# Keys and values of a token fetched from a table in DRAM instead of selected by matmuls

## What was changed

Keys and values are projected in f32 and each batch's rows are stored to a table in DRAM. A table row holds, for one segment number, the keys and values of all four offsets (8 KB); the store writes every projected row four times, each time one table row further down. GpSimd then fetches, for each tile, one table row per token with an indirect DMA (128 rows of 8 KB, 1 MB) into one of 8 slots in SBUF. VectorE's product reads the keys there. GpSimd weighs the values in place, and its two additions go: TensorE multiplies each of the four weighed products with the identity and accumulates them in PSUM, so it turns and sums at once. One-hot matrices, table halves, their scale and ScalarE's copies of values go too. The loads of inputs are reordered between the stores of the tables, the first-norm statistics of the first batch move to VectorE, and PSUM banks are divided anew.

```diff
-    U = LKV + KW - 1
-    UE = U + KW - 1
+    KR = 96
+    TS = KR + KW - 1
+    NS = 8
...
-        onehot = a_r.put("onehot", [UE, KW, NT * P], BF16)
-        kvtab = a_r.put("kvtab", [U, NB, 2, 2 * D], F16)
+        kv = a_r.put("kv", [P, NS, KW, 2, D], F32)
...
+        kv_rows = [nc.dram_tensor(f"kv_rows{b}", (TS, KW * 2 * D), F32, kind="Internal").ap() for b in range(NB)]
...
+        def table_at(b):
+
+            return bass.AP(tensor=kv_rows[b].tensor, offset=0,
+                           ap=[[KW * 2 * D, KR], [(KW + 1) * 2 * D, KW], [1, 2 * D]])
...
+            def store_table(b):
+
+                if b == 0:
+                    sp.wait_ge(s_edges, 16 * NB)
+                sp.wait_ge(s_kvrow, b + 1)
+                sp.dma_start(table_at(b), kvrow[:, b, :].unsqueeze(1).broadcast_to([KR, KW, 2 * D])).then_inc(s_table[b], 16)
+
+            def load_x(b):
+                sp.dma_start(xres[:, TB * b:TB * (b + 1), :], x_d[b]).then_inc(s_x[b], 16)
+
+            store_table(0)
+            sp.wait_ge(*fetched(0))
             sp.dma_start(wo_ld[:], w_o.rearrange("(c p) d -> p c d", p=P)).then_inc(s_wo, 16)
+            load_x(1)
+            sp.wait_ge(*fetched(3))
+            store_table(1)
             sp.dma_start(win_ld[:], w_in.rearrange("(c p) f -> p c f", p=P)).then_inc(s_win, 16)
-            for b in range(1, NB):
-                sp.dma_start(xres[:, TB * b:TB * (b + 1), :], x_d[b]).then_inc(s_x[b], 16)
+            load_x(2)
+            store_table(2)
+            sp.wait_ge(*fetched(6))
             sp.dma_start(wout_ld[:], w_out.rearrange("(c p) d -> p c d", p=P)).then_inc(s_wout, 16)
-            for b in range(1, NB):
-                sp.wait_ge(s_oh, b + 2)
-                at = slice(b * LQ, (b + 1) * LQ)
-                for off in range(1, KW):
-                    sp.dma_start(onehot[0:U, off, at], onehot[off:U + off, 0, at]).then_inc(s_shifted[b], 16)
+            load_x(3)
+            store_table(3)
...
+            def fetch(u):
+
+                if u == 0:
+                    pool.wait_ge(s_row, 1)
+                if u % (TB // 2) == 0:
+                    pool.wait_ge(s_table[u // (TB // 2)], 16)
+                if u >= NS // 2:
+                    pool.wait_ge(s_oTp, u - NS // 2 + 1)
+                for n in range(2 * u, 2 * u + 2):
+                    pool.indirect_dma_start(kv[:, n % NS].rearrange("p o s d -> p (o s d)"), None, kv_rows[u // (TB // 2)],
+                                            bass.IndirectOffsetOnAxis(row[:, n:n + 1], 0)).then_inc(fetched(n)[0], 16)
+
             def weigh_pair(u, k):
 
                 nt = 2 if u < NP - 1 else 1
-                v = vsel[k][:, 0:nt]
-                pool.wait_ge(s_vc2, 2 * u + nt)
+                at = 2 * u % NS
+                for t in range(nt):
+                    pool.wait_ge(*fetched(2 * u + t))
                 pool.wait_ge(s_p, u + 1)
-                v3 = v.rearrange("p t o (h d) -> p (t o h) d", h=H)
-                pool.tensor_tensor(v3, v3, pr[k][:, 0:nt].rearrange("p t o h -> p (t o h)").unsqueeze(2)
-                                   .broadcast_to([P, nt * KW * H, HD]), ALU.mult).then_inc(s_pv, 1)
-                pool.wait_ge(s_pv, u + 1)
-                pool.tensor_tensor(v[:, :, 0:2, :], v[:, :, 0:2, :], v[:, :, 2:4, :], ALU.add).then_inc(s_pv2, 1)
-                pool.wait_ge(s_pv2, u + 1)
-                if first(u, 2):
-                    pool.wait_ge(s_oTp, u - 1)
-                pool.tensor_tensor(o[k][:, 0:nt, :], v[:, :, 0, :], v[:, :, 1, :], ALU.add).then_inc(s_o, 1)
+                v4 = kv[:, at:at + nt, :, 1, :].rearrange("p t o (h d) -> p (t o) h d", h=H)
+                pool.tensor_tensor(v4, v4, pr[k][:, 0:nt].rearrange("p t o h -> p (t o) h").unsqueeze(3)
+                                   .broadcast_to([P, nt * KW, H, HD]), ALU.mult).then_inc(s_pv, 1)
...
-            def copy_v(u, t):
-                n = 2 * u + t
-                act.wait_ge(s_vp, n + 1)
-                if first(u, 2):
-                    act.wait_ge(s_o, u - 1)
-                act.activation(vsel[u % 2][:, t].rearrange("p o d -> p (o d)"), ps_v[:], ACT.Copy,
-                               scale=kvs[:, 1, u // (TB // 2):u // (TB // 2) + 1]).then_inc(s_vc2, 1)
...
+            def sum_o(u, free, dst=ps_o):
+
+                pe.wait_ge(s_pv, u + 1)
+                if u == NP - 1:
+                    pe.wait_ge(s_lastpv, 1)
+                if free:
+                    pe.wait_ge(*free)
                 for t in range(2):
                     for c in range(C):
-                        mm = pe.transpose(dst[:, c * 2 * P + t * P:c * 2 * P + (t + 1) * P], o[k][:, t, c * P:(c + 1) * P], ident[:])
+                        for off in range(KW):
+                            mm = pe.matmul(dst[:, c * 2 * P + t * P:c * 2 * P + (t + 1) * P],
+                                           kv[:, (2 * u + t) % NS, off, 1, c * P:(c + 1) * P], ident[:],
+                                           start=(off == 0), stop=(off == KW - 1))
                 mm.then_inc(s_oTp, 1)
-            def gather(dst, col, u, t, done):
-
-                tile = 2 * u + t
-                b = u // (TB // 2)
-                for off in range(KW):
-                    for part in range(2):
-                        mm = pe.matmul(dst[:, off * D:(off + 1) * D],
-                                       onehot[0:U, off, bass.ds(tile * P, P)], kvtab[:, b, part, col:col + D],
-                                       start=(part == 0), stop=(part == 1))
-                mm.then_inc(done, 1)
...
-                dve.wait_ge(s_kp, n + 1)
-                dve.tensor_tensor(prod[t][:], ps_k[:].rearrange("p (o d) -> p o d", o=KW),
+                dve.wait_ge(*fetched(n))
+                dve.tensor_tensor(prod[t][:], kv[:, n % NS, :, 0, :],
                                   q[k][:, t, :].unsqueeze(1).broadcast_to([P, KW, D]), ALU.mult).then_inc(s_prod, 1)
 
...
-                dve.wait_ge(s_vp, 2 * NP)
+                n = 2 * u + 1
+                dve.wait_ge(*fetched(n))
                 dve.wait_ge(s_p, NP)
-                dve.scalar_tensor_tensor(out=prod[1][:].rearrange("p o (h d) -> p (o h) d", h=H),
-                                         in0=ps_v[:].rearrange("p (n d) -> p n d", d=HD), scalar=kvs[:, 1, NB - 1:NB],
-                                         in1=pr[k][:, 1].rearrange("p o h -> p (o h)").unsqueeze(2).broadcast_to([P, KW * H, HD]),
-                                         op0=ALU.mult, op1=ALU.mult).then_inc(s_lastpv, 1)
-                dve.wait_ge(s_lastpv, 1)
-                dve.wait_ge(s_oTp, u - 1)
-                dve.tensor_reduce(o[k][:, 1, :], prod[1][:].rearrange("p o d -> p d o"), AX.X, ALU.add).then_inc(s_olast, 1)
+                v3 = kv[:, n % NS, :, 1, :].rearrange("p o (h d) -> p o h d", h=H)
+                dve.tensor_tensor(v3, v3, pr[k][:, 1].unsqueeze(3).broadcast_to([P, KW, H, HD]),
+                                  ALU.mult).then_inc(s_lastpv, 1)
...
-            def first_onehot(b):
-
-                at = slice(b * LQ, (b + 1) * LQ)
-                dve.wait_ge(s_segp, b + 1)
-                dve.tensor_scalar(onehot[:, 0, at], seg_ps[b], jo[:, 0:1], None, ALU.is_equal).then_inc(s_oh, 1)
...
-            def kv_low(b):
-                dve.wait_ge(s_kvhi, b + 1)
-                t, c0 = kv_ap[b]
-                dve.scalar_tensor_tensor(out=kvtab[:, b, 1, :], in0=t[0:U, c0:c0 + 2 * D], scalar=kvs[0:U, 0, b:b + 1],
-                                         in1=kvtab[:, b, 0, :], op0=ALU.mult, op1=ALU.subtract).then_inc(s_kvlo, 1)
...
+            def first_kv_copy():
+                dve.wait_ge(s_kv, 1)
+                dve.tensor_copy(kvrow[:, 0, :], ps_kv[0:KR, :]).then_inc(s_kvrow, 1)
```

More of the change, by code:

```diff
@@ L125, in flamingo_kernel @@
         prod = pair("prod", [P, KW, D])
-        vsel = [a_r.put(f"vsel{i}", [P, 2, KW, D], F32) for i in range(2)]
-        o, oT, xn2 = pair("o", [P, 2, D]), pair("oT", [P, C, 2 * P]), pair("xn2", [P, 2, D])
+        oT, xn2 = pair("oT", [P, C, 2 * P]), pair("xn2", [P, 2, D])
         pr = pair("pr", [P, 2, KW, H])
@@ L132, in flamingo_kernel @@
         sum1, nmean1, ssq1 = a_r.put("sum1", [P, NT], F32), a_r.put("nmean1", [P, NT], F32), a_r.put("ssq1", [P, NT], F32)
-        unread = [a_r.put(f"unread{i}", [P, 2, D], BF16) for i in range(2)]
-        unread2 = a_r.put("unread2_", [P, 4, D], BF16)
         sum2, nmean2, ssq2 = pair("sum2_", [P, 2]), pair("nmean2_", [P, 2]), pair("ssq2_", [P, 2])
@@ L140, in flamingo_kernel @@
         wq_sum, wq_mean = a_r.put("wq_sum", [P, C], F32), a_r.put("wq_mean", [P, C], F32)
-        ctxT = pre2_r.put("ctxT", [P, C, NB * U], F32)
+        ctxT = pre2_r.put("ctxT", [P, C, NB * KR], F32)
         wkv_at = (pre2_r.at + 31) // 32 * 32
@@ L145, in flamingo_kernel @@
         wkv_ld = pre_r.put("wkv_ld", [P, 2 * C, D], F32)
-        ctx_ld = pre_r.put("ctx_ld", [U, NB, D], F32)
-        seg_b = pre_r.put("seg_b", [UE, LQ], BF16)
```

(144 more changed lines are left out.)

157 lines of the change are left out of this document (47 added, 110 removed).

## What the kernel has to compute

```python
q = layernorm(x) @ Wq.T                       # 4 x 1024 x 256
k, v = split(ctx_kv @ Wkv.T)                  # 4 x 77 x 256 each
gather = seg_id[:, :, None] - arange(4)
neg_mask = gather < 0
gc = clip(gather, 0, 77 - 1)
k_sel, v_sel = k[b_idx, :, gc], v[b_idx, :, gc]
scores = einsum('bhqd,bhqkd->bhqk', q, k_sel) * 16 ** -0.5
probs = softmax(where(neg_mask, -inf, scores))
out = einsum('bhqk,bhqkd->bhqd', probs, v_sel)
x = x + tanh(g_xattn) * (out @ Wo.T)
...
x = x + tanh(g_ffn) * quantised_ffn(layernorm(x))
```

## The kernel as it stood

| | before |
|---|---|
| timed runs, us | 302.12, 303.52, 304.03 (median 303.52) |
| span of the profiled execution, us | 300.0 (its own time stands nowhere apart) |
| busy over the span | TensorE 95%, VectorE 90%, ScalarE 85%, GpSimd 53% |
| granted TensorE clock, mean | 0.998 |
| selecting matmuls (L836) | 512, 62.8 us, 273 ns each |
| products of keys and queries (L1171) | 32, 38.9 us, 1216 ns each |
| sums over a head (L1177) | 32, 38.7 us, 1213 ns each |
| copies of values (L520, ScalarE) | 31, 34.4 us, 1109 ns each |
| GpSimd: weighing (L366), first addition (L369) | 57.2 us and 36.7 us |
| a store of 512 KB from the residual to DRAM | 2.6 us from issue to landing |
| first product starts at | 16.83 us |

### Profiler output for the unedited kernel

The page is one execution under the profiler, slowest core; times in us unless marked ns, Lnnn a source line. Parts: engine busy times, 40 slices in busy tenths (PEclk is TensorE's granted clock), DMA queues, the critical chain, the costliest instruction groups (busy, mean ns, idle before and its releaser), DMA issues.

```text
span 300.0 us, 6240 instructions
## 1 busy us (share of the span) xinstructions
PE 283.5 (95%) x1994; PEld 220.1 (73%) x1994; DVE 269.8 (90%) x522; ACT 254.9 (85%) x518; POOL 158.5 (53%) x101
## 2 busy tenths in 40 slices
PE   6999999999999999999998989999999899999992
PEld 6777787888878888887888844444444688888882
DVE  0899999999999999999999788999997799999992
ACT  2779998799899998789876789889889699999990
POOL 2135789979989889989989202333333001111111
PEclk9999999999999999999999999999999999999999
DMA  7994112000000000000000001111111004444446
GB/s 206 331 414 134 58 39 66 2 0 3 1 0 3 1 2 0 2 0 1 3 0 2 0 3 70 70 70 70 70 70 72 0 0 73 72 70 70 70 70 140
DMA packets 7605, 17.46 MB, mean 58 GB/s; under 512 B 1414, under 2 KB 3918, under 8 KB 7198
## 3 DMA queue, kind: packets, MB, share of 16 engines
q1 hardware_dynamic: 5167, 12.80, 11.7%
q0 software_dynamic: 1008, 3.67, 8.0%
q10 hardware_dynamic: 1407, 0.69, 0.8%
HBM read 7.82 MB, written 7.86 MB: 52 GB/s over the span
## 4 chain that ended last, share of the span: by engine, by line
PE 52%; DVE 31%; POOL 5%; issue 5%; ACT 3%; DMA 2%; ACTq 0%; DVEq 0%; POOLq 0%
PE bank L1098 19%; PE bank L1065 18%; DVE prod L1171 9%; DVE bank L1177 6%; PE bank L856 5%; PE bank L836 4%; DVE xres L1226 2%; POOL vsel L366 2%; DVE xmax L1232 2%; PE bank L814 2%; POOL vsel L369 2%; DMA bin_ld<-in_L_ffn_b_in_dram 2%; DVE bn L1141 1%; DVE srec L1201 1%; DVE smax L1188 1%
## 5 line engine op out<-in xcount | busy, mean ns | idle before, releaser
L836 PE MATMUL bank<-kvtab,onehot 80*128 80x256 f16 x512 | 62.8, 273 | 2.4 <-ACT vsel L520 1.4
L366 POOL TENSOR_TENSOR vsel<-vsel,pr 128x2048 f32<-128x2048 f32 (+1 forms) x16 | 57.2, 3576 | 13.4 <-DVE pr L1207 13.4
L836 PEld LDWEIGHTS bank<-kvtab,onehot 80*128 80x128 bf16 x512 | 49.3, 98 | 12.4 <-ACT vsel L520 2.7
L716 ACT ACTIVATE hidden<-bank,bin__58,zscale 128x512 f32 x64 | 49.3, 778 | 5.0
L1065 PE MATMUL bank<-xhi,win 128*128 128x512 f16 x128 | 48.5, 379 | 0.3 <-DVE xhi L1455 0.3
L1065 PE MATMUL bank<-xlo,win 128*128 128x512 f16 x128 | 48.5, 379 | 0.1
L1529 DVE SCALAR_TENSOR_TENSOR hlo<-hq,rel_wout,hhi 128x512 f16<-128x512 int16 x64 | 45.8, 748 | 0.0
L1473 DVE TENSOR_REDUCE hmax<-hidden (+1 forms) x31 | 36.8, 1215 | 5.6 <-ACT hidden L716 5.3
L1171 DVE TENSOR_TENSOR prod<-bank,q 128x1024 f32<-128x1024 f32 x32 | 38.9, 1216 | 1.8 <-PE bank L836 1.8
L1098 PE MATMUL bank<-wout,hlo 128*128 128x256 f16 x256 | 38.4, 273 | 0.6 <-DVE hlo L1529 0.6
L1177 DVE TENSOR_REDUCE bank<-prod 128x64 f32<-128x1024 f32 x32 | 38.7, 1213 | 0.2
(11 more groups left out here) (170 smaller groups left out, 508.0 us busy)
## 6 DMA issues: line engine op xcount, KB each, us to landing
out_dram<-xres SPq DMA_DIRECT2D x7, 512.0 KB, 2.6
out_dram<-y POOLq DMA_DIRECT2D x7, 512.0 KB, 5.3
xres<-in_x_dram SPq DMA_DIRECT2D x3, 1024.0 KB, 16.8
onehot<-onehot SPq DMA_DIRECT2D x9, 160.0 KB, 2.6
xres<-in_x_dram SPq DMA_DIRECT2D x2, 512.0 KB, 7.0
win_ld<-in_L_ffn_W_in_dram SPq DMA_DIRECT2D x1, 1024.0 KB, 12.3
wout_ld<-in_L_ffn_W_out_dram SPq DMA_DIRECT2D x1, 1024.0 KB, 21.1
wkv_ld<-in_L_xattn_Wkv_dram SPq DMA_DIRECT2D x1, 512.0 KB, 5.0
```

What stands on the lines that cost most here:

```text
L366: pool.tensor_tensor(v3, v3, pr[k][:, 0:nt].rearrange("p t o h -> p (t o h)").unsqueeze(2) .broadcast_to([P, nt * KW * H, HD]), ALU.mult). ...
L716: act.activation(hidden[:, g, f, :], bank, ACT.Gelu, bias=bin_[:, f:f + 1], scale=zscale[:, f:f + 1]).then_inc(s_h, 1)
L836: mm = pe.matmul(dst[:, off * D:(off + 1) * D], onehot[0:U, off, bass.ds(tile * P, P)], kvtab[:, b, part, col:col + D], start=(part == 0), ...
```

## A guess before measuring

VectorE was taken to set the attention stage's pace, a step of two tiles lasting 8.9 us. Sum: 303.5 + 22 + 5 - 4 - 2.3 = 324; likeliest 320 us, as the wait may be partial, range 298 to 333.

## Timing with the edit

The kernel now needs 16.7% more time.

The changed kernel takes 354.86 us (median of 350.9 to 355.2, 4 runs) against 303.6 us of the kernel before: 1.167 times as long (95% interval 1.161 to 1.174). Executions over 1.5% above the fastest of their kernel are left out of the ratios in this document. The profiled execution of the changed kernel is the fastest of its four, 350.9 us, at a mean granted TensorE clock of 0.950; the other three took 354.75 to 355.2 us at 0.918 to 0.927, and no profile shows where these 4 us went. The spans are 349.1 and 300.0 us.

The account below looks back on a forecast made before the run.

Parts of the forecast that it names:

- The direction: Whole kernel: slower by over 1% at chance 0.66, within 1% at 0.07, faster by over 1% at 0.27.
- main cause: Attention steps: VectorE's product, now with keys and queries both from SBUF, may have to wait for GpSimd's weighing; 22 us.
- the longer start: Before the first product: a table store, then a 1 MB fetch and its issue, an estimated 5 us more.
- the end of the attention stage: Two GpSimd additions (2.36 and 1.28 us) give way to about 1.3 us more of TensorE: 2.3 us less.
- lighter first steps: First attention steps: VectorE loses one-hot rows and table halves, about 4 us less.
- Price of that wait: Attention steps: if the product waits for GpSimd's multiplication, each of 14 steps grows by about 1.55 us, 22 us in all.
- may be partial: Product's wait for the weighing: perhaps only partial, so the likeliest case was put at 320 us, not the sum of 324.
- The fetches in the steady steps: Attention steps: fetches move 2 MB per 8.9 us step, below the 309 GB/s rate, into a DMA share of 0.02.
- The strongest way to the other side: VectorE and GpSimd don't block each other, longer start hides: about 297 us; faster by over 1% had chance 0.27.

## Afterwards

### Why the prediction was wrong

Forecast were 320 us, in a range of 298 to 333 us; measured were 354.86 us. The direction and the main cause were right. Three terms of the sum were not: the longer start was put at 5 us and took 18.8, the end of the attention stage was put at 2.3 us shorter and got 8.0 longer, and 4 us were taken off for lighter first steps, which got 3.0 us longer.

What the runs make of the 49.0 us between the profiled executions (349.1 and 300.0 us of span): with the scaled queries put into PSUM, 21.1 us of the time went away; with two loads issued earlier, 10.3 us; with both, 31.2 us. Left were 17.8 us of span: 10.4 us at the start, 0.7 us in the steps and 6.7 us at the end. The medians give the queries 26.2 us of the 51.3 us lost.

**Main cause, as forecast.** The product of keys and queries now has both inputs in SBUF, and VectorE's product waits until GpSimd's weighing of the values, which reads SBUF too, is done. The 32 products grew from 38.9 to 66.3 us, and all 14 long ones ended 1.08 to 1.10 us after a weighing. With the scaled queries put into PSUM alone, everything else as changed but for a few banks and waits, the products were 38.8 us and the kernel took 328.69 us. With 24 of the 32 fetches left out and the queries in SBUF, the products were still 63.7 us, so it isn't the traffic of the fetches. The Trainium skill, page "SBUF — State Buffer", section "Who interferes with whom", says that a VectorE instruction with two SBUF inputs contends with a GpSimd instruction that reads SBUF, for ports that are held as an exclusive lock. The trace agrees, with 1.22 us for a product alone and up to 4.43 us beside a weighing.

**Price of that wait.** It was put at 1.55 us in each of 14 steps, 22 us, from the timeline of the kernel before: a weighing of 3.69 us that starts 2.13 us ahead of the second product. That was close to the 21.1 us (26.2 by the medians) that came back with the queries in PSUM. Of the eleven steps from the fifth pair of tiles to the last (counted from first product to first product), most took about 10.35 us, some 1.4 us over the 8.96 us with queries in PSUM. Four took 11.45 to 11.48 us: there GpSimd issued fetches ahead of the weighing, which started 0.6 to 1.1 us later than in the same steps with these fetches left out, and the product waited 0.9 to 1.1 us longer. Taking 4 us off the sum since the wait "may be partial" was a mistake: the product waited for the end of the weighing each time.

**The longer start, the step that failed most.** It was forecast at 5 us; the second pair's first product came 18.8 us later. Two things were missed. The way through the table was priced from a store of 512 KB (2.6 us) and from a rate for the fetch (3 us). The table's store is of 768 KB; store and fetch took 4.35 and 5.74 us, one behind the other with 0.84 us between them, and the first product came 10.5 us later. And the order of the loads was given no term: the second batch's load, issued behind the first fetch and running beside five more fetches of 1 MB, landed 14.5 us later, and ScalarE's fixed order put statistics of that batch ahead of the first exponentials, which VectorE waited for for 9.0 us. With this load and that of the output weights issued ahead of the first table alone, the second pair's first product started 8.8 us earlier and the profiled execution took 340.56 us in place of 350.9.

**The end, forecast 2.3 us shorter, was 8.0 us longer.** GpSimd's additions went, but there was nothing to gain by it on the chain of waits. TensorE's next-to-last sum writes into the bank in which the scores lie, so it waits for the last probabilities; in the kernel before, the turn in its place had the same wait, and the probabilities were done at 159.77 us, 0.2 us ahead of the last of the two additions. The sum on TensorE was put at 1.3 us over the turn that it replaces, and no row stood behind this figure. The two sums took 3.81 and 3.59 us in place of 0.66 and 0.45, 6.3 us more: each has 16 multiplications with the identity, shown as 32 records, where a turn has four. The last 1.8 us are one more blocked product, 2.98 us long, in the last pair. That the sums cost some 6 us is read from the chains; no run took them out.

**The lighter first steps, forecast 4 us shorter.** One-hot rows and table halves did leave VectorE, but from the second pair's first product to the fifth's it took 28.09 us in place of 25.10. Two things can hold this stretch, and either is enough: without blocked products (queries in PSUM) it took 28.44 us, with a fetch of 11.53 us on the chain of waits, and without that fetch (24 of the 32 left out) 28.25 us, with three blocked products of 3.33 to 3.89 us. Taking the excess of these three, 7.0 us, off 28.25 leaves an estimated 21.2 us, near the 21.1 that the forecast meant; no run had the stretch free of both.

**The fetches in the steady steps, forecast to hide.** With queries in PSUM and all fetches in place they did: a step took 8.96 us, with 9.05 before the change. With both inputs in SBUF, their issue on GpSimd made four steps longer, by up to 1.1 us, as said above.

**The strongest way to the other side** was that the two engines don't block each other, which would have given 297 us. They do, and even without the wait the kernel is slower than before: 319.48 us with the queries in PSUM and the loads first together.

### What to carry to other kernels

Where VectorE sets the pace, moving an operand from PSUM to SBUF is a cost of its own if GpSimd reads SBUF at the same time: look up which GpSimd instruction lies beside it, and charge the rest of that instruction, in full, at each meeting. In this kernel one operand put back into PSUM took the cost away (products of 66.3 us came back to 38.8). Price a change of data source on the path of the first tile too, transfer by transfer in their order, and follow each engine's fixed order to see what stands behind a load that moves. Work taken from engines that don't pace a step (62.8 us of selecting matmuls and 34.4 us of copies here) bought next to nothing: with the wait taken out, a step was 8.96 us in place of 9.05. And work that is moved to another engine needs a price of its own at the ends of a stage, where nothing hides it: here 6.3 us for two sums.

### What the runs showed of the hardware that was not expected

A blocked product doesn't show as idle time. In the changed kernel, waits of VectorE ahead of the product of keys and queries name fetches alone, 11.4 us in all; the 27 us of blocking stand in the product's own length, a mean of 2071 ns with a median of 1224. The mean alone hides this; the spread shows it, and the neighbour on the other engine's timeline.

The blocking goes both ways: the first weighing, which started at 44.76 us, 0.26 us behind a product of 1.22 us, took 4.49 us in place of 3.68, while that product kept its 1.22 us. With queries in PSUM it started 0.25 us behind the product and took 3.68 us.

A product with two SBUF inputs also held up the issue of a fetch. All nine issues that started while a product ran ended 0.80 to 0.89 us after it and took up to 2.06 us. With queries in PSUM no issue but the first (1.23 us) took over 1.02 us.

Fetches of 1 MB by 128 rows of 8 KB took GpSimd about 1.0 us each to issue (median 1016 ns) and landed 5.7 to 14.3 us later, median 7.7. They slowed no product: with the queries in PSUM and the DMA engines at 256 GB/s between 60 and 165 us, none of the 32 took over 1.222 us.
